# Eight-core hybrid layer stack: statistics, flips and a weight load moved in the expert layers' first group and at the start

## The chip, the cores and the metric

The kernel runs on the 8 cores of one Trainium2 chip. Every core works on its own two sequences (2 x 2048 rows of 1024), with no exchange between cores. The time is that of the slowest core, in device microseconds (us), the median of several executions.

## The reference

Four residual layers run over `x` of 16 x 2048 x 1024, each on a layer-normed input: softmax attention with rope, an expert layer, causal linear attention, the expert layer again.

```
x = x + attn_a(layernorm(x))
x = x + ffn(layernorm(x))
x = x + attn_b(layernorm(x))
x = x + ffn(layernorm(x))

def ffn(h):                       # one expert per sequence, chosen from its last row
    sel = argmax(softmax(gelu(h[:, -1] @ Wp1 + bp1) @ Wp2 + bp2))
    t = gelu(h @ W1[sel] + b1[sel])
    r = t @ W2[sel] + b2[sel]
    return h + 0.3 * (r @ Wo + bo)
```

The expert layer's own residual adds its normed input `h`, and the outer line adds `x`, so a row ends as `x + h + 0.3 * (...)`.

## The kernel before, in words

All five engines' instruction streams are written out by hand; nothing is scheduled by a tool. Engines meet only at semaphores: `V(sem, key)` is the count that a named step leaves.

**Softmax attention (phase 0).** A first part loads 16 row tiles of sequence 0, takes their statistics (VectorE, `dve_stats`), turns the variance into a reciprocal root (GpSimd, `pool_rstd`), applies the norm (ScalarE), flips each tile on TensorE and projects keys, values and queries of head pair 0. `FIRST` lists those first projections: keys of groups 0 to 3, values of 0 and 1, query group 0. A key or query group is evicted by VectorE into `raw`, half of its rows are swapped by four small DMAs from SP (`swap_rows`, raw to rsw), and a rope is made of three tensor operations, on GpSimd (`pool_rope`) or, for key groups 2 and 3, on VectorE (`dve_rope`). Then 16 iterations `it` of 32 steps `w` follow, one iteration to a head pair and sequence. Each step has two score blocks, two value blocks and a piece of filler from the table that `plan(it)` builds: projections of the next pair, transposes of attention outputs, output products, and, in `it` 15, the flips of the first four tiles of the expert layer (`f` units). `ln_stats_at` and `ln_apply_at` say behind which step VectorE does statistics and norms of those tiles. Nearly all filler shares PSUM bank 7, so one piece waits until VectorE has evicted the one before. `load_h(j)` brings the projection weights of pair j by three casting DMAs from GpSimd's queue.

**Expert layer (phases 1 and 3, `n`).** Eight groups `G` of 512 rows (four tiles) each: 128 products with `W1` (`pe_hidden`), 8 blocks `jc` of 16 products with `W2`, and 8 blocks `u` of 8 products with `Wo`; ScalarE evicts the first two kinds, VectorE the third, which adds 0.3 of it to the residual. While group G runs, the four tiles of G + 1 are prepared: VectorE statistics, GpSimd root, ScalarE norm (`tile`), eight TensorE transposes (`f_flip`), VectorE copy (`flip_out`). In the same VectorE loop each tile of group G is scaled to `x + h` (`prep`), and GpSimd adds the output bias (`padd`), which VectorE has first multiplied by 0.3 (`bos`). The bias is loaded by SP (`bo3`) only after all stores of the layer before. ScalarE is in order: `tile(4)` stands between evictions of `W2` blocks, and a `W2` block two further on waits for those evictions. In group 0 all of this happens right behind the end of the layer before; in phase 1 the last 18 output products of the attention lie between the 16 `pe_hidden` blocks (`TAIL`).

## Time and profile before

| what | value |
|---|---|
| median of 3 runs | 2863.6 us (2863.52 to 2863.84) |
| profiled execution, its own time | 2865.56 us |
| its span on the slowest core (core 0) | 2863.9 us |
| spans of the 8 cores | 2845.2 to 2863.9 us |
| TensorE busy | 2760.8 us (96%) |
| ScalarE, GpSimd, VectorE busy | 1626.7, 1022.4, 1013.0 us |
| mean granted TensorE clock | 0.994 to 0.998 of full speed |

TensorE is busy nearly throughout, so a time is read here from its gaps: each row of its timeline carries, in brackets, the idle time ahead of it and the engine that ended it. A gap has a second part, which the granted clock shows: at half clock (1.2 instead of 2.4 GHz) the same row takes up to twice as long. What other engines do matters only where a TensorE row names them.

### The profile page before, as it was taken

Reading aid. Unit: us, or ns where it says so; the run is one execution under the profiler, and the core shown is the slowest. Engines: PE = TensorE matmul, PEld = TensorE weight load, DVE = VectorE, ACT = ScalarE, POOL = GpSimd, SP = SyncE. Lnnn points to the kernel's source line nnn. Section 1 sums busy time; section 2 is a strip of 40 time slices with the busy share of each in tenths; the row PEclk is TensorE's granted clock in tenths of the full one; section 3 lists DMA queues with packets and bytes.
Section 4 is the critical chain, followed back from the end, with each engine's and each line's share of the span. In section 5 each row is a group of like instructions: output and inputs, shape, how many; then the busy total and the mean of one; then the engine's idle time right before and its main releaser. Section 6 shows DMA issues by size and latency. Waiting matters only on the chain.

```text
span 2863.9 us, 68854 instructions; the slowest of 8 cores (2845.2 to 2863.9 us)
## 1 busy us (share of the span) xinstructions
PE 2760.8 (96%) x25552; PEld 1520.7 (53%) x25922; DVE 1013.0 (35%) x1880; ACT 1626.7 (57%) x1900; POOL 1022.4 (36%) x1121
## 2 busy tenths in 40 slices
PE   5999999999999999999999999999999999999999
PEld 3666666666666655444444444555555544444444
DVE  6222235422222232322222214666666522222221
ACT  5899999988888996132223323455454522222222
POOL 5545455544444352132252213233334322232221
PEclk9999999999999999999999999999999999999999
DMA  6141123222122248623454115122215361443110
GB/s 153 34 70 32 45 67 89 46 72 69 47 72 66 78 101 191 174 67 89 108 117 100 60 53 139 67 75 75 71 58 131 68 148 55 111 95 97 62 56 35
DMA packets 106240, 239.21 MB, mean 84 GB/s; under 512 B 21888, under 2 KB 42432, under 8 KB 105920
## 3 DMA queue, kind: packets, MB, share of 16 engines
q1 hardware_dynamic: 77392, 173.65, 18.8%
q0 software_dynamic: 28528, 61.14, 13.8%
q8 instruction: 220, 3.60, 0.5%
q14 instruction: 100, 0.82, 0.1%
HBM read 211.92 MB, written 67.11 MB: 97 GB/s over the span
## 4 chain that ended last, share of the span: by engine, by line
PE 92%; issue 2%; DMA 2%; DVE 2%; ACT 1%; POOL 1%; SPq 0%; another core or an unknown queue 0%; DVEq 0%; ACTq 0%; POOLq 0%
PE wide L1129 15%; PE wide L1151 14%; PE bank L1042 10%; PE wide L1022 9%; PE wide L1182 8%; PE wide L1203 8%; PE bank L988 7%; PE bank L992 4%; PE bank L1305 4%; PE bank L1203 4%; PE bank L999 4%; PE wide L1234 1%; PE wide L914 1%; DMA f_xt<-xs 1%; PE bank L914 1%
## 5 line engine op out<-in xcount | busy, mean ns | idle before, releaser
L1729 ACT ACTIVATE e_sb<-wide 128x1024 bf16<-128x1024 f32 x1024 | 972.5, 1035 | 97.7 <-PE wide L1022 73.2
L1151 PE MATMUL wide<-h_sb,w2s 128*128 128x512 bf16 x2000 | 452.0, 381 | 8.1 <-ACT rs_sb L1764 5.7
L1737 ACT ACTIVATE h_sb<-wide,b1f 128x512 bf16<-128x512 f32 x256 | 175.9, 687 | 479.8 <-PE wide L1129 476.5
L1129 PE MATMUL wide<-f_xnT,w1s 128*128 128x512 bf16 x2002 | 445.1, 379 | 2.7 <-issue 0.2
L1042 PE MATMUL bank<-v_h,e_sb 128*128 128x65 bf16 x8192 | 348.0, 194 | 9.0 <-DVE on L1368 4.3
L1042 PEld LDWEIGHTS bank<-v_h,e_sb 128*128 128x128 bf16 x8192 | 285.7, 98 | 118.8 <-issue 118.1
L1022 PE MATMUL wide<-q_h,k_h 64*128 64x256 bf16 x4096 | 319.7, 273 | 10.6 <-ACT e_sb L1729 7.6
L1129 PEld LDWEIGHTS wide<-f_xnT,w1s 128*128 128x128 bf16 x2048 | 199.9, 98 | 241.0 <-issue 0.9
L1151 PEld LDWEIGHTS wide<-h_sb,w2s 128*128 128x128 bf16 x2048 | 199.3, 98 | 237.6 <-issue 9.5
L552 POOL TENSOR_TENSOR rt<-rsw,sin_t 128x512 bf16<-128x512 bf16 x126 | 145.5, 1155 | 356.6 <-DMA rsw<-raw 356.6
L1764 ACT ACTIVATE rs_sb<-wide,b2f 128x512 bf16<-128x512 f32 x128 | 87.8, 687 | 323.2 <-PE wide L1151 323.2
L1022 PEld LDWEIGHTS wide<-q_h,k_h 64*128 64x128 bf16 x4096 | 155.8, 94 | 188.1 <-issue 156.3
L988 PE MATMUL bank<-a_xT,a_wh 128*128 128x512 bf16 x835 | 224.3, 378 | 11.8 <-DVE o_new L1394 1.3
L1182 PE MATMUL wide<-wof,rs_sb 128*128 128x512 bf16 x1004 | 222.6, 379 | 1.1
L548 POOL TENSOR_TENSOR rt<-raw,cos_t 128x512 bf16<-128x512 bf16 x126 | 145.6, 1156 | 143.8 <-DVE raw L1384 143.6
L519 POOL TENSOR_SCALAR rn<-mv 128x1 f32<-128x1 f32 x128 | 30.4, 237 | 459.3 <-DVE mv L1359 455.6
L1542 DVE COPY f_xnT<-bank 128x1024 bf16<-128x1024 bf16 x56 | 38.7, 691 | 383.9 <-PE bank L914 383.9
L656 POOL TENSOR_TENSOR f_xt<-f_xt,bo_bc 128x1024 f32<-128x1024 f32 x64 | 148.3, 2347 | 47.4 <-DVE r L1561 46.6
L1182 PEld LDWEIGHTS wide<-wof,rs_sb 128*128 128x128 bf16 x1024 | 99.6, 98 | 117.3
L1579 DVE SCALAR_TENSOR_TENSOR f_xt<-wide,f_xt 128x512 f32<-128x512 f32 x128 | 88.5, 691 | 200.1 <-PE wide L1182 200.1
L1831 ACT ACTIVATE eq<-qsub 128x1024 bf16<-128x1024 f32 x32 | 33.8, 1057 | 214.1 <-DVE qsub L1627 214.0
L707 POOL TENSOR_TENSOR qn__243<-eq,sm 128x1024 bf16<-128x1024 bf16 x32 | 60.9, 1902 | 255.5 <-DVE sm L1644 255.5
(261 smaller groups left out, 3338.7 us busy)
## 6 DMA issues: line engine op xcount, KB each, us to landing
f_xt<-xs SPq DMA_DIRECT2D x64, 512.0 KB, 4.1
x_res<-xin SPq DMA_DIRECT2D x44, 512.0 KB
rsw<-raw SPq DMA_DIRECT2D x512, 32.0 KB, 1.9
xs<-x_res SPq DMA_DIRECT2D x32, 512.0 KB
xs<-f_xt SPq DMA_DIRECT2D x32, 512.0 KB
b_xt<-xs SPq DMA_DIRECT2D x32, 512.0 KB, 3.4
xs<-b_xt SPq DMA_DIRECT2D x32, 512.0 KB
yout<-f_xt SPq DMA_DIRECT2D x32, 512.0 KB
```

The lines of the kernel that those rows point to most:

```text
L548: g.tensor_tensor(rt1[:, i % 2, :], raw[i % 3][:], cos_t[:, sl], ALU.mult).then_inc(sm["rop"], N("rop"))
L552: g.tensor_tensor(rt2[:, i % 2, :], rsw[i % 3][:], sin_t[:, sl], ALU.mult).then_inc(sm["rop"], N("rop"))
L656: g.tensor_add(f.xt[:, k % 8, :], f.xt[:, k % 8, :], f.bo[:]).then_inc(sm["padd"], N("padd", (n, k)))
L988: ins = t.matmul(half[b], w[:, "kq".index(kind), c, :], xT[g_][:, c, :], start=(c == 0), stop=(c == 7))
L1022: ins = t.matmul(wide[i % 3][:, hh, kl * 256:(kl + 1) * 256], k_h[it % 2][r, kc * 128:(kc + 1) * 128], q_h[it % 2][r, G * 256:(G + 1) * 25 ...
L1042: ins = t.matmul(o_ps[:, qb * 2 + hh, 0:65], e_sb[i % NE][:, a:a + 128], v_h[it % 2][:, 2 * m + kl, hh, 0:65], start=(m == 0 and kl + qb + ...
L1129: ins = t.matmul(half[fc % 2], f.w1[s][:, c, fc * 128:(fc + 1) * 128], f.xnT[G % 2][:, c, :], start=(c == 0), stop=(c == NCH - 1))
L1151: ins = t.matmul(half[2 + jc % 2], f.w2[s][fc // 8][:, fc % 8, jc * 128:(jc + 1) * 128], f.h[:, fc, :], start=(fc == 0), stop=(fc == NFC - 1))
L1182: ins = t.matmul(half[4 + hf], f.rs[:, jc, tl * 128:(tl + 1) * 128], f.wo[:, jc, hf * 512:(hf + 1) * 512], start=(jc == 0), stop=(jc == NC ...
L1203: ins = t.matmul(half[b0 + hf], b_xnT[:, j % 2, cc, :], w[:, cc, hf * 512:(hf + 1) * 512], start=(cc == 0), stop=(cc == NCH - 1))
L1729: a.activation(e_sb[i % NE][:], wide[i % 3][:].rearrange("p a b -> p (a b)"), AF.Exp, scale=INV_SCALE_A).then_inc(sm["ex"], N("ex", i))
L1737: a.activation(F_[n].h[:, fc, :], half[fc % 2], AF.Gelu, bias=b1f[:, s, fc:fc + 1]).then_inc(sm["hev"], N("hev", (n, G, fc)))
```

## The change

Four places are edited; no arithmetic is added or removed.

- **Group 0 of both expert layers.** VectorE scales the bias just ahead of the fourth tile's statistics, no longer ahead of the first's. ScalarE's `tile(4)` and `tile(5)` move from behind the second `W2` eviction to behind the fifth, `tile(6)` and `tile(7)` behind the last. TensorE flips tiles 4 and 5 behind blocks `jc` 6 and 7 (they stood behind 3 and 4), and tiles 6 and 7 between the output blocks, behind `u` 1 and 3 (they stood behind `jc` 6 and 7). VectorE's copies follow the same order.
- **Phase 1, GpSimd.** The load of `Wo` waits for the last output product of the attention alone, no longer for the bias.
- **Start.** `load_h(1)` moves from behind the eleventh root to behind the rope of key group 1; the first projections of pair 1 begin a step later (3 to 4), and query group 2 of pair 0 moves from step 9 to step 3.
- **Iteration 15.** The statistics of tiles 0 and 1 of the expert layer move from steps 6 and 7 to 9 and 10; the norm of tile 0 moves from behind `f` unit 3 (step 8) to step 12.

```diff
-            for g_, w in ((1, 2), (2, 9), (3, 16)):
+            for g_, w in ((1, 2), (2, 3), (3, 16)):
                 put_unit(w, ("q", 0, g_), 8)
-            project((3, 10, 18), (4, 4), (4, 4), (4, 4))
+            project((4, 10, 18), (4, 4), (4, 4), (4, 4))
...
-        if it == 15 and w in (6, 7):
-            return [(1, w - 6)]
+        if it == 15 and w in (9, 10):
+            return [(1, w - 9)]
...
-        if it == 15 and w == 1:
-            return [(1, 2)]
+        if it == 15 and w in (1, 12):
+            return [(1, 2 if w == 1 else 0)]
...
-        return [(1, (unit[1] + 1) % 4)] if unit[0] == "f" and unit[1] != 1 else []
+        return [(1, (unit[1] + 1) % 4)] if unit[0] == "f" and unit[1] in (0, 2) else []
...
             pool_rstd(g, (n, 0, tt))
-            if tt == 10:
-                load_h(g, 1)
...
         pool_rope(g, ("k", 0, 1))
+        load_h(g, 1)
...
         if n == 1:
             g.wait_ge(sm["fmm"], V("fmm", ("o", 1, 31)))
-        g.wait_ge(sm["bo3"], V("bo3", n))
+        else:
+            g.wait_ge(sm["bo3"], V("bo3", n))
         load_w(g, n, "wo", f.wo, dr["fWo"])
...
-                flips = (3, 4, 6, 7) if G == 0 else (1, 3, 5, 7)
+                flips = (6, 7) if G == 0 else (1, 3, 5, 7)
...
                 ins.then_inc(sm["om"], N("om", (n, k, hf)))
+                if G == 0 and u in (1, 3):
+                    f_flip(t, n, 6 + u // 2)
...
-        v.wait_ge(sm["bo3"], V("bo3", n))
-        v.tensor_scalar_mul(f.bo[:], f.bo[:], 0.3).then_inc(sm["bos"], N("bos", n))
         for G in range(2 * NG):
             for tl in range(4):
                 k = G * 4 + tl
+                if k == 3:
+                    v.wait_ge(sm["bo3"], V("bo3", n))
+                    v.tensor_scalar_mul(f.bo[:], f.bo[:], 0.3).then_inc(sm["bos"], N("bos", n))
...
-                for tl in range(4):
+                for tl in range(4 if G > 0 else 2):
...
                                        ).then_inc(sm["res"], N("res", (n, k, hf)))
+                if G == 0 and u in (1, 3):
+                    flip_out(6 + u // 2)
...
-                    if jc == 1:
+                    if jc == 4:
                         tile(4)
                         tile(5)
-                    if jc in (4, 5):
-                        tile(jc + 2)
+                    if jc == NCH - 1:
+                        tile(6)
+                        tile(7)
```

On TensorE, group 0 of phase 1, before (L1151 are `W2` products, L914 the flips of `f_xn`, L1182 the `Wo` products, L1129 the `W1` products of group 1):

```order
L1151 MATMUL wide<-h_sb_144,w2s_140 128x512 x8
L914 MATMUL bank<-ident,f_xn_149 128x128 x8
L1151 MATMUL wide<-h_sb_144,w2s_139 128x512 x8
L1151 MATMUL wide<-h_sb_144,w2s_140 128x512 x8
L914 MATMUL bank<-ident,f_xn_149 128x128 x8
L1182 MATMUL wide<-wof_143,rs_sb_147 128x512 x64
L1129 MATMUL wide<-f_xnT_146,w1s_137 128x512 x128
```

The same place in the changed kernel:

```order
L914 MATMUL bank<-ident,f_xn_149 128x128 x8
L1151 MATMUL wide<-h_sb_144,w2s_139 128x512 x8
L1151 MATMUL wide<-h_sb_144,w2s_140 128x512 x8
L914 MATMUL bank<-ident,f_xn_149 128x128 x8
L1182 MATMUL wide<-wof_143,rs_sb_147 128x512 x16
L914 MATMUL bank<-ident,f_xn_149 128x128 x8
L1182 MATMUL wide<-wof_143,rs_sb_147 128x512 x16
L914 MATMUL bank<-ident,f_xn_149 128x128 x8
L1182 MATMUL wide<-wof_143,rs_sb_147 128x512 x32
```

The last two of the four flips now stand between output blocks, and no flip is left ahead of the seventh `W2` block.

On VectorE, where the attention's last eviction (L1402) ends and group 0 of phase 1 begins, before (bo_bc is the bias, st and mv the statistics, r the scale of `prep`):

```order
L1402 TENSOR_TENSOR x_res_109<-x_res_109,bank 128x512 x2
L1549 TENSOR_SCALAR bo_bc_148<-bo_bc_148 128x1024
L1356 BN_STATS st_51<-f_xt_150 128x6 x2
L1359 BN_AGGR mv<-st_51 128x2
L1561 TENSOR_SCALAR r_1_151<-rn 128x1
```

In the changed kernel the bias row stands behind the third tile:

```order
L1564 TENSOR_SCALAR r_1_151<-rn 128x1
L1567 TENSOR_SCALAR f_xt_150<-f_xt_150,r_1_151,rn 128x1024
L1555 TENSOR_SCALAR bo_bc_148<-bo_bc_148 128x1024
L1358 BN_STATS st_51<-f_xt_150 128x6 x2
L1361 BN_AGGR mv<-st_51 128x2
```

So statistics of tiles 4, 5 and 6 no longer stand behind the wait for the bias; those of tile 7 do.

On GpSimd, at the start, before (L519 to L523 make a root, L537 issues the three weight loads of pair 1):

```order
L523 TENSOR_SCALAR rn<-mv,rn 128x1
L537 DMA a_wh_65<-aWk 128x1024
L537 DMA a_wh_65<-aWq 128x1024
L537 DMA a_wh_65<-aWv 128x1024
L519 TENSOR_SCALAR rn<-mv 128x1
```

In the changed kernel (k_h is the rope of key group 1):

```order
L552 TENSOR_TENSOR rt_97<-rsw_96,sin_t 128x512
L554 TENSOR_TENSOR k_h_98<-rt_67,rt_97 128x512
L537 DMA a_wh_65<-aWk 128x1024
L537 DMA a_wh_65<-aWq 128x1024
L537 DMA a_wh_65<-aWv 128x1024
L548 TENSOR_TENSOR rt_67<-raw_93,cos_t 128x512
```

The loads moved behind all roots and behind GpSimd's three first ropes.

## Rows read from the trace of the kernel before

**Rows 1.** The page, part 4: the chain that ended last, shares by engine

```profile
PE 92%; issue 2%; DMA 2%; DVE 2%; ACT 1%; POOL 1%; SPq 0%; another core or an unknown queue 0%; DVEq 0%; ACTq 0%; POOLq 0%
```

**Rows 2.** Spans and mean granted clock of cores 0 and 7

```profile
core 0: 2863.9 us, clock 0.995
...
core 7: 2858.5 us, clock 0.994
```

**Rows 3.** TensorE timeline, core 0, phase 1 (start, us, row, count, [idle before <-releaser])

```profile
1193.16 13.98 PE L1151 MATMUL wide<-h_sb,w2s 128*128 128x512 bf16 x63
1208.93 0.61 PE L914 MATMUL bank<-ident,f_xn 128*128 128x128 bf16 x8 [1.80 <-ACT f_xn L1682]
1212.27 5.08 PE L1151 MATMUL wide<-h_sb,w2s 128*128 128x512 bf16 x15 [2.73 <-ACT rs_sb L1764]
...
1242.70 27.57 PE L1129 MATMUL wide<-f_xnT,w1s 128*128 128x512 bf16 x125
```

**Rows 4.** VectorE timeline, core 0, the bias of phase 1

```profile
1203.35 0.69 DVE L1549 TENSOR_SCALAR bo_bc<-bo_bc 128x1024 f32<-128x1024 f32 x1 [9.23 <-DMA bo_bc<-fbo]
```

**Rows 5.** TensorE timeline, core 0, phase 3

```profile
2313.19 13.98 PE L1151 MATMUL wide<-h_sb,w2s 128*128 128x512 bf16 x63
2329.14 0.61 PE L914 MATMUL bank<-ident,f_xn 128*128 128x128 bf16 x8 [1.97 <-ACT f_xn L1682]
2332.71 4.65 PE L1151 MATMUL wide<-h_sb,w2s 128*128 128x512 bf16 x15 [2.96 <-ACT rs_sb L1764]
...
2362.71 27.57 PE L1129 MATMUL wide<-f_xnT,w1s 128*128 128x512 bf16 x125
```

**Rows 6.** VectorE timeline, core 0, phase 3: statistics of tile 4

```profile
2324.16 1.29 DVE L1356 BATCH_NORM_STATS2 st<-f_xt 128x6 f32<-128x512 f32 x2 [16.52 <-DMA f_xt<-xs]
```

**Rows 7.** TensorE timeline, core 1, the same stretch of phase 3

```profile
2305.48 13.98 PE L1151 MATMUL wide<-h_sb,w2s 128*128 128x512 bf16 x64
...
2348.71 1.46 PE L1129 MATMUL wide<-f_xnT,w1s 128*128 128x512 bf16 x6
```

**Rows 8.** TensorE timeline, core 7, the same stretch of phase 1

```profile
1191.86 13.98 PE L1151 MATMUL wide<-h_sb,w2s 128*128 128x512 bf16 x64
...
1242.42 7.93 PE L1129 MATMUL wide<-f_xnT,w1s 128*128 128x512 bf16 x36
```

**Rows 9.** TensorE timeline, core 7, the same stretch of phase 3

```profile
2312.84 13.98 PE L1151 MATMUL wide<-h_sb,w2s 128*128 128x512 bf16 x64
...
2357.36 2.97 PE L1129 MATMUL wide<-f_xnT,w1s 128*128 128x512 bf16 x13
```

**Rows 10.** GpSimd timeline, core 0, ropes at the start and in iteration 2

```profile
45.99 1.15 POOL L552 TENSOR_TENSOR rt<-rsw,sin_t 128x512 bf16<-128x512 bf16 x1 [3.25 <-DMA rsw<-raw]
...
58.72 1.15 POOL L554 TENSOR_TENSOR k_h<-rt,rt 128x512 bf16<-128x512 bf16 x1
...
214.88 1.15 POOL L552 TENSOR_TENSOR rt<-rsw,sin_t 128x512 bf16<-128x512 bf16 x1 [7.18 <-DMA rsw<-raw]
```

**Rows 11.** VectorE timeline, core 0: evictions into raw, and one rope of its own

```profile
35.76 0.75 DVE L1384 TENSOR_SCALAR raw<-wide,bk_c 128x512 bf16<-128x512 f32 x1 [1.02 <-PE wide L988]
...
61.85 0.75 DVE L1384 TENSOR_SCALAR raw<-wide,bk_c 128x512 bf16<-128x512 f32 x1 [2.32 <-PE wide L988]
...
66.47 0.42 DVE L1417 TENSOR_TENSOR rt<-rsw,sin_t 128x512 bf16<-128x512 bf16 x1 [2.33 <-DMA rsw<-raw]
...
205.02 0.74 DVE L1384 TENSOR_SCALAR raw<-bank,bk_c 128x512 bf16<-128x512 f32 x1
```

**Rows 12.** Windows, core 0, start: window, length, busy us (count) per engine, PEclk, DMA

```profile
48.60:62.96 14.36, 7.79 (x41) 4.16 (x41) 4.05 (x8) 6.90 (x7) 9.84 (x15) 0.76 0.07 16
64.95:68.20 3.25, 3.25 (x36) 3.05 (x36) 0.85 (x2) 2.27 (x3) 0.00 (x0) 0.56 0.08 20
69.48:71.43 1.95, 1.95 (x40) 1.85 (x38) 0.00 (x0) 1.30 (x2) 0.00 (x0) 1.00 0.00 0
```

**Rows 13.** TensorE timeline, core 0, iteration 15

```profile
1072.82 1.03 PE L1042 MATMUL bank<-v_h,e_sb 128*128 128x65 bf16 x16 [0.85 <-DVE on L1368]
```

More of the change, by code:

```diff
@@ L1157, in pe_ffn @@
                     pe_router(t, n, 1, jc // 2, 4)
-                flips = (3, 4, 6, 7) if G == 0 else (1, 3, 5, 7)
+                flips = (6, 7) if G == 0 else (1, 3, 5, 7)
                 if jc in flips and G + 1 < 2 * NG:
-                    if G == 0 and jc == 3:
+                    if G == 0 and jc == 6:
                         if n == 1:
```

## Prediction

> **What bounds the kernel now.** I read the shares of the chain that ended last first: TensorE holds 92% of it [rows 1]. So a change is worth what it takes out of TensorE's own timeline on the slowest core, and I read next the spans: core 0 ends last at 2863.9 us, core 7 at 2858.5 [rows 2]. Cores do not meet, so each core's gain counts for itself and the new time is that of whichever ends last then. Then I went through TensorE's timeline of core 0 at the four edited places and looked only for bracketed idle time and for rows longer than their like.
>
> In group 0 of phase 1 the reader is to see 64 `W2` products without a gap, then 1.80 us until a flip, which waits for ScalarE's norm, then 2.73 us until the next `W2` block, which waits for a ScalarE eviction queued behind the norms; and then a row of 5.08 us for 15 products where 16 take 3.50 us by the row ahead (63 in 13.98, a record missing) [rows 3]. The norm is late because VectorE stood for 9.23 us on the bias [rows 4]. In phase 3 the same two waits stand, 1.97 and 2.96 us, and a 4.65 us row [rows 5]; there VectorE waited 16.52 us for the tile itself [rows 6], not for the bias.
>
> **The change, part by part.**
>
> *Group 0 of phase 1.* From the first `W2` product to the first `W1` product of group 1, core 0 takes 1242.70 - 1193.16 = 49.54 us [rows 3]. What the same instructions take without a wait is shown by core 1 in phase 3, whose row list has no bracket in that stretch: 2348.71 - 2305.48 = 43.23 us [rows 7]. The work is the same 128 `W2` products, four flips and 64 `Wo` products. So at most 6.31 us can go: 4.53 of waiting and 1.78 of half clock and small change. Does all of it go? VectorE now does statistics of tile 4 as soon as its evictions end, some 9 us before the bias row. The bias row, with the wait for it, is now ahead of tile 7's statistics; behind it stand those, the fourth `prep`, all copies of flips, and on GpSimd all additions of the bias. Counting 3.50 us a block from 1193.16, ScalarE reaches `tile(4)` at about 1211, `tile(6)` at about 1222, and the first sum wants its biased row at about 1223.5. The bias was scaled by 1203.35 + 0.69 = 1204.0; statistics, root and four additions follow in some 4 and 2.4 us steps, so the cover is 10 us or more. The flips between outputs need a norm that ScalarE makes during the first two output blocks, 3.50 us, and each displaces no product. I take the whole: **-6.31**. Moving the `Wo` load 10 us earlier puts 2 MB of casting traffic beside the loads of tiles 6 and 7 and the bias; with that cover I cost it at nothing, and return to it as a rival.
>
> *Group 0 of phase 3.* Here 2362.71 - 2313.19 = 49.52 us [rows 5], so 6.29 us at most. The bias was not what held VectorE, so only the later places help. Tile 4 came at 2324.16 [rows 6]; its statistics and root end some 3.5 us later, about 2327.7. Before, ScalarE wanted that from about 2320 on; now it wants it behind the fifth eviction, about 2313.2 + 5 x 3.50 + 0.7 = 2331. So 3 us are left over, and tile 5 has about 2. I take **-6.29**, with 0 as the other end if the loads come 5 us later still.
>
> *Other cores.* Core 7 gains 50.56 - 43.23 = 7.33 us in phase 1 [rows 8] and 44.52 - 43.23 = 1.29 in phase 3 [rows 9]: 2858.5 - 8.6 = 2849.9. Core 0 comes to 2863.9 - 12.6 = 2851.3 and stays the last, by little.
>
> *Iteration 15.* A value block waited 0.85 us for VectorE's division [rows 13], because the statistics of tile 1 stood just ahead of it. At steps 9 and 10 they stand behind one division and well ahead of the next. On the other side the norm of tile 0 now ends little before its flip at step 14, so a wait of the same size could come there. Bounds -0.85 and +0.85; I take **-0.85**, since the new norm has a whole step without filler (13) between itself and the flip.
>
> *The start.* The three weight loads of pair 1 go out of the first rope's way. Key group 0 was evicted by 35.76 + 0.75 = 36.51 and its swapped rows came for 45.99, that is 9.48 us later; where no weight load ran, the same took 66.47 - 62.60 = 3.87 us [rows 10, 11]. GpSimd waited 3.25 us for it [rows 10], and behind that wait stood the roots of tiles 13 to 15, which TensorE wanted: between 48.60 and 62.96 it was idle for 14.36 - 7.79 = 6.57 us and its granted clock fell to 0.76 on the mean [rows 12]. But the loads then start when GpSimd's third rope ends, at 58.72 + 1.15 - 3.25 = 56.6 us, and that is just where key group 3 is evicted in the new order (62.6 less some 3 to 6 us). Beside a weight load such a swap took 9.12 us in iteration 2 (205.76 to 214.88) [rows 10, 11]. So VectorE, which makes that rope, can start its second half at about 56.7 + 9.1 = 65.8 to 68.9, against 66.47 before; and since it evicts in order, the next value projection, whose predecessor shares bank 7, waits for it. TensorE then stands still before that projection and starts it at half clock: 32 products took 3.25 us at 0.56 and 1.95 us at 1.00 [rows 12], so 1.30 more. What is won before the first score is lost behind it. Bounds: -6.57, all the idle time, and about +2.4 + 1.3 = +3.7, the later swap and the half clock together. I take **0**, the end that the rows of a swap beside a weight load speak for. The step shifts in the table (query group 2 at step 3, pair 1 at step 4) keep the number of products; they move ropes on GpSimd but no row on the path waits for them there, at nothing.
>
> A page speaks against this reading. The Trainium skill, "DMA: Bandwidth & Descriptors", section "Queues, rings and completion order", says that each DMA engine takes turns between the queues that have work, packet by packet; by that, the small swap would not have to sit out a weight load, and the start would give its whole idle time. The rows, 9.48 and 9.12 us beside a load and 3.87 without, bear it out poorly [rows 10, 11]. It is the first rival below.
>
> *Sum.* Against the profiled execution, 2865.56 us (span 2863.9 and 1.66 around it): -6.31 - 6.29 - 0.85 + 0 = -13.50, giving 2852.1. That execution stood 1.96 us above the median of the runs, 2863.6, so the forecast is **2850.1 us**.
>
> **The rivals.**
>
> *The start gains in full.* The swap of key group 3 comes in 4 us as in quiet stretches, and the 6.57 us of idle time [rows 12] go: 2850.1 - 6.6 = 2843.5. For it: the loads and the swap are on different queues. Against it: the two long swaps [rows 10].
>
> *Phase 3 keeps its wait.* On core 0 it was the tile's load, not the order, that was late [rows 6]. If it comes 5 us later relative to the products, nothing is won there: 2850.1 + 6.29 = 2856.4. For it: all eight tiles, `Wo` and the last gathers are loaded at once. Against it: core 1 had no wait at all in that stretch [rows 7], and the new place leaves 3 us.
>
> *Slower: the `Wo` load of phase 1 in front of tile 6.* Its place is group 0 of phase 1: the load is now issued at about 1193.3, ahead of tile 6, tile 7 and the bias on the shared DMA engines, and VectorE is in order. TensorE's third flip wants tile 6 at about 1225; every microsecond by which statistics, root and norm end later is one of waiting. It decides from a landing at about 1221 on, and it takes one at 1235, some 40 us after the issue, to eat the 13.5 us; the longest load in these rows kept VectorE for 16.52 us [rows 6]. Price at a landing at 1242: 2850.1 + 20 = 2870.
>
> *The change doesn't do what it says.* Two of the terms stay away together, the flips between outputs costing what the waits cost: about 2863, no change.
>
> **How the numbers follow.** Forecast 0.61, with a range of its own of 2848 to 2853; start in full 0.15; phase 3 keeps its wait 0.13; no change 0.07; slower 0.04. The range reaches from the one neighbour to the other, 2843.5 to 2856.4, and leaves out some 0.15. A measurement of this kernel can tell about 0.2%, 5.7 us, from no change: 2857.9 and below is faster. The first three cases lie there, 0.89; same 0.07, slower 0.04.
>
> **What would show it.** In the new trace the stretch from the first `W2` to the first `W1` product should be 43.2 us on core 0 in both phases, with no bracket; VectorE's bias row should stand behind three tiles and wait, if at all, without anyone on TensorE naming it. In iteration 15 the 0.85 us wait should be gone. At the start the wait of 3.25 us on GpSimd should go and a wait of some 4 to 6 us should appear ahead of the value projection behind the first scores, with the clock at half after it. The forecast is wrong if that last wait is missing (then the time is near 2844), or if ScalarE still waits for a root in phase 3, or if another core than 0 ends last with a stall that this trace doesn't have.

## Result and the profile after

The changed kernel takes 2854.3 us where the kernel before, beside it, takes 2864.4: a ratio of 0.9962 (95% interval 0.9951 to 0.9973), that is 10.9 us less, between 7.7 and 14.0 (the two medians lie 10.1 apart). In some executions the four cores of one half of the chip (0 to 3 or 4 to 7) run at a lower mean clock, as in one of the ten here with 3211.7 us; such executions are left out of every ratio and mean below. The forecast was 13.45 us less. The profiled execution took 2857.24 us. Of the page's part 4, the shares of the chain that ended last, which answer to [rows 1]:

```profile
PE 95%; issue 1%; DVE 1%; ACT 1%; POOL 1%; another core or an unknown queue 0%; DMA 0%; SPq 0%; DVEq 0%; ACTq 0%; POOLq 0%
```

The spans and mean granted clock of three cores (for [rows 2]). Core 0 has gone from last to the middle, and core 4 now ends last:

```profile
core 0: 2846.4 us, clock 0.997
...
core 4: 2855.6 us, clock 0.995
...
core 7: 2851.0 us, clock 0.997
```

**Group 0 of both expert layers.** TensorE's timeline of core 0 in phase 1, for [rows 3] (start, us, row, count, idle ahead and its releaser):

```profile
1188.88 24.34 PE L1151 MATMUL wide<-h_sb,w2s 128*128 128x512 bf16 x110
1213.05 0.61 PE L914 MATMUL bank<-ident,f_xn 128*128 128x128 bf16 x8
1213.50 3.62 PE L1151 MATMUL wide<-h_sb,w2s 128*128 128x512 bf16 x15
1216.95 0.61 PE L914 MATMUL bank<-ident,f_xn 128*128 128x128 bf16 x8
1217.40 3.62 PE L1182 MATMUL wide<-wof,rs_sb 128*128 128x512 bf16 x16
1220.85 0.61 PE L914 MATMUL bank<-ident,f_xn 128*128 128x128 bf16 x8
...
1232.10 23.26 PE L1129 MATMUL wide<-f_xnT,w1s 128*128 128x512 bf16 x105
```

and in phase 3, for [rows 5]:

```profile
2302.27 24.34 PE L1151 MATMUL wide<-h_sb,w2s 128*128 128x512 bf16 x110
...
2345.50 27.79 PE L1129 MATMUL wide<-f_xnT,w1s 128*128 128x512 bf16 x126
```

No bracket is left. From the first `W2` product to the first `W1` product it is 1232.10 - 1188.88 = 43.22 us and 2345.50 - 2302.27 = 43.23, where 49.54 and 49.52 stood. It is 43.22 or 43.23 on all 8 cores in both phases; before, the cores' mean was 49.06 in phase 1 and 45.79 in phase 3.

**The start.** TensorE's timeline of core 4 around the first scores:

```profile
54.58 1.89 PE L988 MATMUL wide<-a_xT,a_wh 128*128 128x512 bf16 x8 [1.33 <-DVE a_xT L1448]
57.75 0.83 PE L1022 MATMUL wide<-q_h,k_h 64*128 64x256 bf16 x12 [1.29 <-DVE raw L1386]
...
62.18 0.68 PE L1042 MATMUL bank<-v_h,e_sb 128*128 128x65 bf16 x16
67.98 3.57 PE L992 MATMUL bank<-a_wh,a_xT 128*128 128x128 bf16 x32 [5.12 <-DVE v_h L1390]
```

The first scores come at 57.75, on this core 61.21 before (on core 0 62.96, the end of the first window of [rows 12]). Then a value projection waits 5.12 us, and its 32 products run at half clock, 0.50 in its own window, for 3.57 us; at full clock 32 products took 1.95 us [rows 12]:

```profile
67.98:71.55 3.57, 3.57 (x34) 3.37 (x36) 0.00 (x0) 0.00 (x0) 0.00 (x0) 0.50 0.00 0
```

VectorE's rows of that core say why: the eviction of key group 3 and the second half of its rope, with the swap between:

```profile
56.65 0.75 DVE L1386 TENSOR_SCALAR raw<-wide,bk_c 128x512 bf16<-128x512 f32 x1 [2.32 <-PE wide L988]
...
66.28 0.42 DVE L1419 TENSOR_TENSOR rt<-rsw,sin_t 128x512 bf16<-128x512 bf16 x1 [7.35 <-DMA rsw<-raw]
```

From 57.40 to 66.28 are 8.88 us for a swap that took 3.87 on core 0 before [rows 11].

**All cores.** Worked out from each core's timeline; step 17 is the first flip of attention outputs (`tr`) of an iteration:

| core | 0 | 1 | 2 | 3 | 4 | 5 | 6 | 7 | mean |
|---|---|---|---|---|---|---|---|---|---|
| step 17 of iteration 0, before | 107.0 | 106.3 | 104.4 | 106.3 | 104.6 | 106.3 | 103.9 | 106.2 | 105.6 |
| after | 106.8 | 103.6 | 106.5 | 105.1 | 107.0 | 104.6 | 105.1 | 105.5 | 105.5 |
| step 17 of 14 to step 17 of 15, before | 67.1 | 65.0 | 64.3 | 64.1 | 64.0 | 65.4 | 63.6 | 66.9 | 65.1 |
| after | 64.8 | 63.6 | 60.7 | 63.4 | 70.6 | 66.5 | 66.3 | 63.1 | 64.9 |
| first `W2` product of phase 1, before | 1193.2 | 1189.1 | 1184.9 | 1191.1 | 1191.1 | 1190.9 | 1183.8 | 1191.9 | 1189.5 |
| after | 1188.9 | 1183.9 | 1189.6 | 1187.3 | 1196.9 | 1186.9 | 1190.2 | 1193.0 | 1189.6 |

So the two expert stretches gave what there was, and up to phase 1 the mean core won nothing. Core 4 reaches phase 1 at 1196.85, 3.7 us later than the slowest core before; its iteration 15 of 70.57 us, against core 0's 67.14, makes up 3.4 of them. TensorE is idle for 9.3 us of it, against 7.9 there, and its mean granted clock is 0.93 against 0.95; the waits are of the kinds that core 0 had before (on VectorE, on ScalarE, on nothing that the trace names).

### The profile page after: what moved, and what is told of

Same layout as the page of the kernel before. It is cut to its first block, busy times and chain, and to the rows that moved or that the text cites. A ratio compares the mean times of both kernels' runs of the same rounds, so it can differ in the third digit from the quotient of the medians.

```text
span 2855.6 us, 69223 instructions; the slowest of 8 cores (2841.8 to 2855.6 us)
## 1 busy us (share of the span) xinstructions
PE 2786.3 (98%) x25922; PEld 1520.8 (53%) x25922; DVE 1015.6 (36%) x1880; ACT 1626.2 (57%) x1900; POOL 1023.7 (36%) x1121
## 4 chain that ended last, share of the span: by engine, by line
PE 95%; issue 1%; DVE 1%; ACT 1%; POOL 1%; another core or an unknown queue 0%; DMA 0%; SPq 0%; DVEq 0%; ACTq 0%; POOLq 0%
PE wide L1151 15%; PE wide L1129 15%; PE bank L1042 11%; PE wide L1022 9%; PE wide L1182 8%; PE wide L1205 8%; PE bank L988 7%; PE bank L992 4%; PE bank L1307 4%; PE bank L999 4%; PE bank L1205 4%; PE wide L1236 1%; PE wide L914 1%; PE bank L914 1%; PE bank L995 1%
## 5 line engine op out<-in xcount | busy, mean ns | idle before, releaser
L1734 ACT ACTIVATE e_sb<-wide 128x1024 bf16<-128x1024 f32 x1024 | 971.9, 1036 | 105.1 <-PE wide L1022 81.6
L1151 PE MATMUL wide<-h_sb,w2s 128*128 128x512 bf16 x2048 | 452.0, 379 | 0.0
L1129 PE MATMUL wide<-f_xnT,w1s 128*128 128x512 bf16 x2048 | 447.9, 379 | 0.8 <-ACT h_sb L1742 0.8
L1129 PEld LDWEIGHTS wide<-f_xnT,w1s 128*128 128x128 bf16 x2048 | 199.9, 98 | 241.8 <-issue 1.8
L1151 PEld LDWEIGHTS wide<-h_sb,w2s 128*128 128x128 bf16 x2048 | 198.8, 98 | 230.8
L988 PE MATMUL bank<-a_xT,a_wh 128*128 128x512 bf16 x984 | 257.3, 379 | 3.8 <-issue 2.3
L1182 PE MATMUL wide<-wof,rs_sb 128*128 128x512 bf16 x1024 | 224.3, 379 | 0.0
L519 POOL TENSOR_SCALAR rn<-mv 128x1 f32<-128x1 f32 x128 | 31.3, 245 | 458.6 <-DVE mv L1361 454.8
L1182 PEld LDWEIGHTS wide<-wof,rs_sb 128*128 128x128 bf16 x1024 | 99.4, 98 | 116.3
L707 POOL TENSOR_TENSOR qn__243<-eq,sm 128x1024 bf16<-128x1024 bf16 x32 | 60.9, 1902 | 254.9 <-DVE sm L1649 254.9
```

Source lines behind the costliest of these rows:

```text
L988: ins = t.matmul(half[b], w[:, "kq".index(kind), c, :], xT[g_][:, c, :], start=(c == 0), stop=(c == 7))
L1129: ins = t.matmul(half[fc % 2], f.w1[s][:, c, fc * 128:(fc + 1) * 128], f.xnT[G % 2][:, c, :], start=(c == 0), stop=(c == NCH - 1))
L1151: ins = t.matmul(half[2 + jc % 2], f.w2[s][fc // 8][:, fc % 8, jc * 128:(jc + 1) * 128], f.h[:, fc, :], start=(fc == 0), stop=(fc == NFC - 1))
L1182: ins = t.matmul(half[4 + hf], f.rs[:, jc, tl * 128:(tl + 1) * 128], f.wo[:, jc, hf * 512:(hf + 1) * 512], start=(jc == 0), stop=(jc == NC ...
L1734: a.activation(e_sb[i % NE][:], wide[i % 3][:].rearrange("p a b -> p (a b)"), AF.Exp, scale=INV_SCALE_A).then_inc(sm["ex"], N("ex", i))
```

## Experiments

Two numbers are given of a timed run: the ratio to the kernel before, and the mean of the 8 cores' spans over its executions, which is steadier than the slowest core. That mean is 2854.5 us before (13 executions) and 2847.5 for the change (9). In three other sets of executions of the kernel before it was 2854.3, 2854.8 and 2855.1, so differences below about 0.8 us say nothing.

**Which part carries the gain.** First the expert layers' edits alone, with start and iteration 15 put back (against the change):

```diff
-            for g_, w in ((1, 2), (2, 3), (3, 16)):
+            for g_, w in ((1, 2), (2, 9), (3, 16)):
...
-        if it == 15 and w in (9, 10):
-            return [(1, w - 9)]
+        if it == 15 and w in (6, 7):
+            return [(1, w - 6)]
...
+            if tt == 10:
+                load_h(g, 1)
...
-        load_h(g, 1)
```

> Only the edits of the expert layers' group 0, on the kernel before; start and iteration 15 stay as they were. Theory (the whole gain comes from these two stretches): first W2 to first W1 product 43.2 us in both phases on every core, time 10 to 12 us under before, the same as the whole change within 2 us; GpSimd's 3.25 us wait at the start stays. Rival (a part of the gain comes from the start or from iteration 15): 43.2 us as well, but only some 6 us under before.

Measured: 0.9954 (0.9941 to 0.9968), mean 2846.2, that is 8.3 us under before; the stretches lost 49.06 - 43.22 + 45.79 - 43.23 = 8.4 on the mean core. Both are 43.22 or 43.23 everywhere. The theory holds: the gain is whole without the rest, and by the ratio, 13 us, somewhat more than the 10 to 12 expected.

Then the counterpart, the expert layers put back (against the change):

```diff
-                flips = (6, 7) if G == 0 else (1, 3, 5, 7)
+                flips = (3, 4, 6, 7) if G == 0 else (1, 3, 5, 7)
...
-                if k == 3:
-                    v.wait_ge(sm["bo3"], V("bo3", n))
-                    v.tensor_scalar_mul(f.bo[:], f.bo[:], 0.3).then_inc(sm["bos"], N("bos", n))
...
-                    if jc == 4:
+                    if jc == 1:
```

> The start and iteration 15 as changed, the expert layers as before. Theory: nothing left, within 2 us of before; the first score at 57 to 58.5 instead of 61.5 to 63 us, but the first flip of attention outputs (step 17) at 105 to 106 as before, because a wait of some 5 us ahead of a value projection and a projection at half clock give it back. Rival (the start gains): 4 to 6 us under before, step 17 at about 100.

Measured: 1.0005 (0.9996 to 1.0015), mean 2856.1, 1.6 above before; the theory holds. Step 17 of iteration 0 comes at 104.7 to 106.8. Over the profiles with the new start (this, the change and the one with the load of `Wo` below) it comes at 105.9 on the mean of 24 cores, over those with the old start (before and three of the kernels here) at 104.6 on the mean of 32. The start does not gain; by the cores' mean it loses 1.3 us (the single executions lie at 105.5 to 106.1 with it and at 103.8 to 105.6 without).

**Which of the expert layers' edits.** Only the wait of the `Wo` load put back (against the change):

```diff
         if n == 1:
             g.wait_ge(sm["fmm"], V("fmm", ("o", 1, 31)))
-        else:
-            g.wait_ge(sm["bo3"], V("bo3", n))
+        g.wait_ge(sm["bo3"], V("bo3", n))
```

> The whole change, but in phase 1 too the load of Wo waits for the bias, as before. Theory (the earlier load of Wo is not needed and does no harm): first W2 to first W1 product of phase 1 43.2 us, as with the whole change. Rival (Wo is late without it): the first output block, some 29 us into the stretch, waits for the load, 44 to 48 us.

Measured: 43.22 to 43.28 us on all cores (one execution, 2857.8 us; its slowest core came to phase 1 at 1198.5). The theory holds. Next, only the bias row moved (against the kernel before):

```diff
-        v.wait_ge(sm["bo3"], V("bo3", n))
-        v.tensor_scalar_mul(f.bo[:], f.bo[:], 0.3).then_inc(sm["bos"], N("bos", n))
...
+                if k == 3:
+                    v.wait_ge(sm["bo3"], V("bo3", n))
+                    v.tensor_scalar_mul(f.bo[:], f.bo[:], 0.3).then_inc(sm["bos"], N("bos", n))
```

> The kernel before, with only VectorE's bias row moved behind the third tile; norms, flips and the load of Wo stay where they were. Theory (VectorE's stand on the bias made phase 1's norms late, the tile's own load those of phase 3): phase 1 falls from 46.2 to 50.6 us to 43.2 to 45 us, phase 3 stays spread between 43.2 and 49.5 us with several cores above 45. Rival (the norms are late in phase 1 for the load of the tile too): phase 1 stays at 46 to 50 us.

Measured: phase 1 44.7 to 49.2 us, mean 46.4; phase 3 43.2 to 48.2; one execution, 2866.2 us. Neither theory nor rival: about half of phase 1's loss goes. ScalarE's timeline of core 5, which kept 49.2, shows what is left, and GpSimd's why:

```profile
1203.36 1.24 ACT L1683 ACTIVATE f_xn<-f_xt,rn 128x1024 bf16<-128x1024 f32 x1 [7.38 <-POOL rn L523]
```

```profile
1199.69 1.59 POOL L528 DMA_DIRECT2D wof<-fWo  x2 [75.59 <-DMA bo_bc<-fbo]
1201.36 0.24 POOL L519 TENSOR_SCALAR rn<-mv 128x1 f32<-128x1 f32 x1
```

The statistics of tile 4 were done at 1190.6 (VectorE's row 1190.39, 0.21). The root was not, because GpSimd, in order too, stood on the same bias ahead of the `Wo` load, and the roots stand behind that load. In the kernel before it stood there as well, on core 0:

```profile
1203.80 1.59 POOL L528 DMA_DIRECT2D wof<-fWo  x2 [74.63 <-DMA bo_bc<-fbo]
1205.72 0.24 POOL L519 TENSOR_SCALAR rn<-mv 128x1 f32<-128x1 f32 x1 [0.33 <-DVE mv L1359]
```

Two engines waited for the bias, and the row that named GpSimd's was not read. The bias row and the earlier `Wo` load together, without the later places, were not run. Last, only the places of norms and flips moved (against the kernel before):

```diff
-                flips = (3, 4, 6, 7) if G == 0 else (1, 3, 5, 7)
+                flips = (6, 7) if G == 0 else (1, 3, 5, 7)
...
-                    if jc == 1:
+                    if jc == 4:
                         tile(4)
                         tile(5)
-                    if jc in (4, 5):
-                        tile(jc + 2)
+                    if jc == NCH - 1:
+                        tile(6)
+                        tile(7)
```

> The kernel before, with only the norms and flips of tiles 4 to 7 at their later places; bias row and load of Wo stay. Theory (the later places leave about 4 us more than a norm behind the bias row needs, its end at 1204 against a wish at 1211): 43.2 us in both phases on every core, as the whole change, so either half of the edit suffices in phase 1 and this half alone in phase 3. Rival (the bias row has to move as well): phase 3 43.2, phase 1 above 45 us.

Measured: 43.22 or 43.23 us in both phases on all cores; one execution, 2851.1 us. TensorE, core 0, phase 1:

```profile
1183.03 24.34 PE L1151 MATMUL wide<-h_sb,w2s 128*128 128x512 bf16 x110
...
1226.25 27.79 PE L1129 MATMUL wide<-f_xnT,w1s 128*128 128x512 bf16 x126
```

The places are enough by themselves. With them, neither the bias row nor the `Wo` load has to move.

**The start.** The whole change, with the loads held until the swap has landed:

```diff
         pool_rope(g, ("k", 0, 1))
+        i = ROPED.index(("k", 0, 3))
+        g.wait_ge(sm[f"sw{i % 3}"], V(f"sw{i % 3}", ("k", 0, 3)))
         load_h(g, 1)
```

> The whole change, and GpSimd's three weight loads of pair 1 wait until the swapped rows of key group 3 have landed. Theory (the swap of key group 3 is slow because of the loads beside it): that swap takes about 4 us instead of 8.9, the wait of some 5 us ahead of the value projection and its half clock go, step 17 at 99 to 101 us on every core, time 5 to 7 us under the whole change, some 2848. Rival (the swap is slow for another reason, or the loads then come late for pair 1's first projection at step 4): swap again 8 to 9 us or a new wait at step 4, time as the whole change or above.

Measured: 0.9941 (0.9923 to 0.9959), executions of 2847.8, 2849.3 and 2851.2 us, mean of the spans 2841.9, 5.6 under the change. Step 17 comes at 98.9 to 99.9 on all cores, 6.5 earlier on the mean. VectorE, TensorE and GpSimd on core 0:

```profile
56.55 0.75 DVE L1388 TENSOR_SCALAR raw<-wide,bk_c 128x512 bf16<-128x512 f32 x1 [2.32 <-PE wide L990]
...
61.12 0.43 DVE L1421 TENSOR_TENSOR rt<-rsw,sin_t 128x512 bf16<-128x512 bf16 x1 [2.29 <-DMA rsw<-raw]
```

```profile
62.83 1.95 PE L994 MATMUL bank<-a_wh,a_xT 128*128 128x128 bf16 x32
```

```profile
61.56 0.64 POOL L537 DMA_DIRECT2D a_wh<-aWk  x1 [4.88 <-DMA rsw<-raw]
```

The swap takes 3.82 us, the projection has no bracket and runs at full clock (1.95 us), and GpSimd's new wait costs nobody anything: it had 15.0 to 17.6 us of idle time behind the loads in the changed kernel. The theory holds.

How much of the load does the harm? One of the three ahead, two behind:

```diff
...
-        load_h(g, 1)
+        load_h(g, 1, "k")
+        i = ROPED.index(("k", 0, 3))
+        g.wait_ge(sm[f"sw{i % 3}"], V(f"sw{i % 3}", ("k", 0, 3)))
+        load_h(g, 1, "qv")
```

> The whole change, with one of the three weight loads (keys) issued where the change has it and the other two once the swapped rows of key group 3 have landed. Swap beside three loads 8.9 us, beside none 3.8. Theory (the swap sits out what was queued ahead of it, so it pays by the bytes): about 5.5 us, a third of the delay, step 17 at 100 to 103 us. Rival (turn by turn between queues: the swap's few packets meet as many packets of one load as of three): 8 to 9 us as with all three, step 17 at 105 to 107.

Measured: the swap takes 4.33 to 4.84 us (3.80 to 3.83 with none, 7.01 to 9.14 with three), step 17 at 99.4 to 101.2; one execution, 2848.1 us, mean of the spans 2841.9. The rival falls. The theory's number was too high: one load adds 0.5 to 1.0 us, three add 3.2 to 5.3, so it is not a third each. VectorE, core 0:

```profile
55.81 0.75 DVE L1390 TENSOR_SCALAR raw<-wide,bk_c 128x512 bf16<-128x512 f32 x1 [2.32 <-PE wide L992]
...
60.89 0.43 DVE L1423 TENSOR_TENSOR rt<-rsw,sin_t 128x512 bf16<-128x512 bf16 x1 [2.80 <-DMA rsw<-raw]
```

When the loads land says more. On core 4 of the changed kernel SP issues the four DMAs of the swap one after another, from 57.5 to 59.3, and GpSimd the three loads at 56.75, 57.39 and 57.92, so the third load too is issued ahead of three of the four. From issue to landing (least, median, most) the loads and the swap's DMAs take:

```profile
L537 POOL DMA_DIRECT2D a_wh<-aWv x1: 552/552/552, 57.9 to 57.9; - x1
DMA to landing us min/median/max: 4.7/6.8/7.6
...
L776 SPq DMA_DIRECT2D rsw<-raw x4: 507/590/598, 57.5 to 59.3; - x4
DMA to landing us min/median/max: 6.5/6.8/6.9
```

The last load lands at 65.5 and the last of the swap at 66.2. On all 8 cores the swap ends 0.3 to 0.8 us behind the third load, and with one load ahead about 0.8 behind that one. So the theory's order fits, the swap ending behind the loads issued ahead of it; its price by the byte does not, because one load has landed 4.0 to 4.7 us after its issue, hardly later than the swap by itself. Whether the swap stands still until then or moves by turns is not shown.

**Iteration 15 and the spread of the cores.** With the start mended, cores still came to phase 1 between 1178.5 and 1191.4. The gathers of `W2` were thinned out there (against the kernel with the load behind the swap):

```diff
-    GATHER_W2 = [15 * 32 + w for w in (8, 9, 11, 12, 14, 15, 17, 18, 20, 21, 23, 24, 26, 27, 29, 30)]
+    GATHER_W2 = [15 * 32 + w for w in (8, 13, 18, 23, 28)]
...
+        for c in range(5, NFC):
+            g.wait_ge(sm["hm"], V("hm", (n + 1, 0, c - 5)))
+            gather_w2(g, n + 1, 0, range(c, c + 1))
```

> As the kernel with the load behind the swap, and of the 16 gathers of W2 that GpSimd issues during iteration 15 only 5 stay there; the other 11 follow one by one behind the hidden blocks of phase 1's first group. Theory (what spreads the cores in iteration 15 is the traffic of the gathers, beside which engines wait for code and data): step 17 of iteration 14 to step 17 of iteration 15 in 60 to 63 us on every core instead of 62.6 to 69.7, the slowest core 3 to 5 us under the kernel with the load behind the swap, some 2845. Rival (the spread comes from elsewhere, or moves with the gathers into the tail): within 2 us of it, with step 17 of iteration 15 to the first W2 product longer than 101 to 103.5 us.

Measured: 0.9929 (0.9917 to 0.9942), 2845.3 us, mean 2838.8, 3.1 under the kernel with the load behind the swap. Not where expected: iteration 15 still spreads, 60.9 to 67.1 us, but from its step 17 to the first `W2` product all 8 cores now take 100.8 us, where the change had 101.1 to 104.7, and the waits on "issue" there are gone. On core 7 VectorE's add of the residual stands still with no releaser that the trace knows, and TensorE behind it:

```profile
1065.30 0.69 DVE L1410 TENSOR_TENSOR x_res<-x_res,bank 128x512 f32<-128x512 f32 x1 [7.63 <-remote]
```

```profile
1066.24 0.98 PE L1009 MATMUL bank<-ident,a_xn 128*128 128x128 bf16 x8 [2.75 <-DVE x_res L1410]
```

From 1060.72 on four gathers stand in a row on GpSimd, three of `W1` and one of its bias. So the last gathers of `W1` were moved too:

```diff
-    GATHER_W1 = [14 * 32 + w for w in (11, 15, 20, 24, 27, 31, 35, 38)]
+    GATHER_W1 = [14 * 32 + w for w in (11, 15, 20, 24, 27, 33, 37, 41)]
-    GATHER_W2 = [15 * 32 + w for w in (8, 13, 18, 23, 28)]
+    GATHER_W2 = [15 * 32 + w for w in (14, 19, 24, 29)]
...
-        for c in range(5, NFC):
-            g.wait_ge(sm["hm"], V("hm", (n + 1, 0, c - 5)))
+        for c in range(4, NFC):
+            g.wait_ge(sm["hm"], V("hm", (n + 1, 0, c - 4)))
```

> As the kernel with the paced gathers, and the last three gathers of W1 come 2 to 3 steps later (iteration 15, steps 1, 5 and 9), the first four of W2 at steps 14 to 29. In the kernel with paced gathers the slowest cores lost 2.75 to 3.63 us where VectorE's residual add waited for nothing the trace shows and four gathers stood in a row. Theory (it waited for a load that shares the DMA engines with the bunched gathers): that wait goes, step 17 to step 17 of iteration 15 under 64 us on every core, time 1 to 3 us under the kernel with paced gathers, some 2843. Rival (the wait is not the gathers' doing): the same wait on two or three cores, time 2845.

Measured: 0.9934 (0.9916 to 0.9953), mean 2839.3. That wait is down to 1.1 us at most and iteration 15 takes 60.7 to 63.9 us, as the theory had it; but the stretch behind it takes 100.7 to 102.7 again, and the time is the same. With no `W2` gather in iteration 15:

```diff
-    GATHER_W2 = [15 * 32 + w for w in (14, 19, 24, 29)]
+    GATHER_W2 = []
...
-        for c in range(4, NFC):
-            g.wait_ge(sm["hm"], V("hm", (n + 1, 0, c - 4)))
+        for c in range(NFC):
+            g.wait_ge(sm["hm"], V("hm", (n + 1, 0, c // 2)))
```

> As the one before, with all 16 gathers of W2 behind the hidden blocks of phase 1's first group, two to a block. Theory (each gather in iteration 15 costs the spread of the cores): iteration 15 at 60.5 to 63 us on every core, tail 100.8 us if gathers there disturb nobody, time 2841 to 2843. Rival (they disturb the tail as they did iteration 15): tail above 101.5 us on several cores, time 2845 or more.

Measured: 0.9935 (0.9916 to 0.9954), mean 2839.0; iteration 15 60.7 to 65.2, behind it 100.7 to 100.8. The tail stays clean and the time is again the same: the spans of the cores still lie between 2835.6 and 2842.1 us. That spread is made ahead of the tail: from step 17 of iteration 0 to step 17 of iteration 14 the cores take 915.2 to 919.2 us, and then the 60.7 to 65.2 of iteration 15. What makes the first of these no run here has touched. On this quieter ground the edit of iteration 15 was undone:

```diff
-        if it == 15 and w in (9, 10):
-            return [(1, w - 9)]
+        if it == 15 and w in (6, 7):
+            return [(1, w - 6)]
...
-        if it == 15 and w in (1, 12):
-            return [(1, 2 if w == 1 else 0)]
+        if it == 15 and w == 1:
+            return [(1, 2)]
...
-        return [(1, (unit[1] + 1) % 4)] if unit[0] == "f" and unit[1] in (0, 2) else []
+        return [(1, (unit[1] + 1) % 4)] if unit[0] == "f" and unit[1] != 1 else []
```

> As the kernel with all W2 gathers in the tail, with the edit of iteration 15 undone (statistics of tiles 0 and 1 at steps 6 and 7, norm of tile 0 at step 8). Theory (the edit is worth the wait of 0.83 to 0.85 us that it removes): that wait is back on all cores and the mean of the spans over cores and runs is 0.5 to 1.2 us above the kernel with the edit. Rival (the later norm costs as much ahead of its flip at step 14): means within 0.3 us.

Measured: 0.9933 (0.9917 to 0.9949), mean 2838.5, 0.5 below the kernel with the edit (3 and 4 executions). The wait is back, of 0.80 to 0.85 us on seven cores and 0.50 on one; on core 7 as

```profile
1060.40 0.66 PE L1048 MATMUL bank<-v_h,e_sb 128*128 128x65 bf16 x16 [0.83 <-DVE on L1376]
```

and yet nothing is lost. Inconclusive, neither theory nor rival: the edit takes out its wait, and the time does not show it.

**The least that is needed.** Places, load behind the swap, gathers of `W2` in the tail (with those of `W1` a little later); the table, the bias row, the `Wo` load and iteration 15 as before (against the kernel just told of):

```diff
-            for g_, w in ((1, 2), (2, 3), (3, 16)):
+            for g_, w in ((1, 2), (2, 9), (3, 16)):
...
-            project((4, 10, 18), (4, 4), (4, 4), (4, 4))
+            project((3, 10, 18), (4, 4), (4, 4), (4, 4))
...
-        else:
-            g.wait_ge(sm["bo3"], V("bo3", n))
+        g.wait_ge(sm["bo3"], V("bo3", n))
...
-                if k == 3:
-                    v.wait_ge(sm["bo3"], V("bo3", n))
-                    v.tensor_scalar_mul(f.bo[:], f.bo[:], 0.3).then_inc(sm["bos"], N("bos", n))
...
```

> The kernel before with three edits only: norms and flips of tiles 4 to 7 at their later places, pair 1's weight loads behind the swap of key group 3, and the gathers of W2 in the tail (those of W1 2 to 3 steps later). The table of first projections, the bias row, the load of Wo and iteration 15 stay as before. Theory (these three carry all that was gained): 43.2 us in both expert stretches, step 17 of iteration 0 at 99 to 101.5 us, mean of the spans 2838 to 2840.5, time 2844 to 2847, the same as with the whole change beneath. Rival (pair 1's first projection at step 3 now waits for weights that are issued at 61.6 us): step 17 at 102 us or later, time 2848 or more.

Measured: 0.9926 (0.9912 to 0.9941), median 2843.9 us, mean 2838.3; both stretches 43.22 or 43.23, step 17 at 99.0 to 99.8. The theory holds. This kernel beats both: about 21 us under before and 10 under the change (17 and 9 by the mean of the spans).

## Why the prediction was right, and where it was not

**Expert layers: right, to 0.02 us.** Forecast -6.31 and -6.29 on core 0, measured 49.54 - 43.22 = 6.32 and 49.52 - 43.23 = 6.29. (The prediction's terms add up to -13.45; the -13.50 written there is 0.05 off.) The places in time were right too: `tile(4)` was put 17.8 us into the stretch and `tile(6)` 28.8, and ScalarE does them 18.1 and 28.9 in:

```profile
1206.99 2.36 ACT L1687 ACTIVATE f_xn<-f_xt,rn 128x1024 bf16<-128x1024 f32 x2
...
1217.80 2.36 ACT L1687 ACTIVATE f_xn<-f_xt,rn 128x1024 bf16<-128x1024 f32 x2
```

**The cause named there: half right.** "The norm is late because VectorE stood for 9.23 us on the bias" is one of two reasons. GpSimd stood on it as well, and the `Wo` edit, costed at nothing as an earlier load, is in fact what frees the roots from it: on core 0 of the changed kernel that load goes out at 1189.60 and the first root follows at 1191.52, where 1203.80 and 1205.72 stood. The kernel with the bias row alone shows what is left without it. The size came out right because the later places cover both.

**The slower rival fell for the reason given.** With `Wo` issued at 1189.60 VectorE waits for tile 6 and tile 7, and still has its statistics of tile 6 done at 1201.8, 16 us ahead of the norm:

```profile
1200.24 1.29 DVE L1358 BATCH_NORM_STATS2 st<-f_xt 128x6 f32<-128x512 f32 x2 [5.32 <-DMA f_xt<-xs]
...
1204.63 0.69 DVE L1555 TENSOR_SCALAR bo_bc<-bo_bc 128x1024 f32<-128x1024 f32 x1 [1.75 <-DMA bo_bc<-fbo]
1207.42 1.29 DVE L1358 BATCH_NORM_STATS2 st<-f_xt 128x6 f32<-128x512 f32 x2 [2.10 <-DMA f_xt<-xs]
```

**Phase 3 did not keep its wait**, on any core. Tile 4 itself came as late as before, on core 0 its statistics start 10.7 us into the stretch against 11.0; the later place covers that, as forecast.

**The start: the mechanism was right, the balance 1.3 us worse.** The wait, its place and its half clock came as forecast: 4 to 6 us expected ahead of the value projection, 3.2 to 5.4 found; a swap of 9.1 us expected, 7.0 to 9.1 found. The term 0 within -6.57 to +3.7 measured +1.3 on the mean core. The half clock cost 3.57 - 1.95 = 1.6 us on core 4, where 1.30 was put. Holding the load back showed that the loads were the whole of it. The Trainium skill, "DMA: Bandwidth & Descriptors", section "Queues, rings and completion order", has each DMA engine take turns between its queues; the start gaining in full was the rival beside that rule, and it fell. Three loads more than doubled the swap's time, 3.8 to 8.9 us, while one added 0.5 to 1.0, so the rule alone does not give the price of a neighbour here.

**Iteration 15: the wait of 0.85 us went, the gain did not show.** Left open above.

**The step that failed is the last one: "core 0 comes to 2851.3 and stays the last, by little".** Core 0 ended at 2846.4, and core 4 was last, if without a stall of a new kind. The sum took 12.6 us from one core of one execution, as if the time at which each core reaches phase 1 stayed. It does not: in the 9 executions of the change six different cores are last. The mean core had 8.4 us in the two stretches (phase 3's 6.29 stood on core 0, and 6.00 on core 3, but nothing on three others) and the start took some back: the mean of the spans fell by 7.0. The slowest core's span stood 8.8 us above the mean before and stands 5.5 above it after, because phase 3's loss fell on cores that were late already (0, 3, 4, 5 and 7, in phase 1 at 1190.9 or later): without that loss the slowest core of the profiled execution before would have stood 4.3 us above the mean, not 8.0. That gave another 3. Together some 10, against 13.45.

So the number came near in part by luck. The time alone, 10.9 less with 7.7 to 14.0, does not tell 10 from 13.45, and 2854.3 lies outside the forecast's own 2848 to 2853 and nearer to the rival of phase 3's wait, 2856.4, which only the traces rule out.

## What to carry to other kernels

Where a step is late, look for every in-order engine that stands on the same thing: the bias held VectorE and GpSimd, and freeing one gave less than half of phase 1's loss. Moving a bulk load out of one small transfer's way moved it into another's here; tie it to the landing of the small one, on an engine that is idle there. Where the time is that of the slowest of many cores, sum a change over the mean core and treat the spread apart, by the means of several executions.

## What the runs showed that was not expected

The swap's price beside loads is far from even: 3.8 us with none, 4.3 to 4.8 with one, 7.0 to 9.1 with three; it ends just behind the last load issued beside it.

With 11 of 16 gathers taken out of iteration 15, the stretch from its step 17 to phase 1, 101.1 to 104.7 us in the change, took 100.8 on every core, although the gathers then ran inside that stretch. Nearly all of the difference is one wait of TensorE without a releaser, which begins 2 to 3 us behind step 17, where the change still issues gathers, and a lower clock after the longest. Core 7 of the change:

```profile
1093.02 1.66 PE L999 MATMUL bank<-a_wo,o_new 128*128 128x512 bf16 x6 [2.07 <-issue]
```

Most of the longer waits of this kind stand at the same places of the program on every core and differ only in length. These places lie multiples of 255 to 256 of TensorE's recorded instructions (products and weight loads) apart: on core 7 of the kernel before, the waits of 1.67, 3.21 and 1.07 us stand 30208 = 118 x 256 and 512 = 2 x 256 apart. (Of 283 neighbouring waits above 0.5 us up to phase 1 in all 14 profiles, 216 lie within a fifth of a whole multiple; chance would give some 113.) It looks as if TensorE waited there for its next block of instructions; that, and how the gathers lengthen it, is argued and not shown.

Phase 3's loss went by pairs of cores, 0 and 1, 2 and 3, 4 and 5, 6 and 7. In the three kernels that have it (before, expert layers put back, bias row alone) the core of a pair that reaches phase 3's stretch first takes 43.2 us and the other 44.5 to 49.5, in 11 of 12 pairs; in the twelfth, whose cores come within 0.4 us, both are long. In the kernel before, tile 4's statistics start 18.7 to 20.3 us behind VectorE's last residual of the layer before on the cores without loss and 23.6 to 27.3 on those with it, so the later core's tile comes later. What the two cores of a pair share there is not shown. It says why core 0's 6.29 us were not every core's: core 0 was the later of its pair.
